# Second attention: the mask product moved ahead of the row scores, and VectorE's work for a later batch moved behind the second maximum

**Profiler page.** The page is one execution under the profiler, slowest core; times in us unless marked ns, Lnnn a source line. Parts: engine busy times, 40 slices in busy tenths (PEclk is TensorE's granted clock), DMA queues, the critical chain, the costliest instruction groups (busy, mean ns, idle before and its releaser), DMA issues.

```text
span 814.4 us, 15775 instructions
## 1 busy us (share of the span) xinstructions
PE 705.2 (87%) x5556; PEld 517.6 (64%) x5556; DVE 502.7 (62%) x1529; ACT 402.7 (49%) x1106; POOL 414.4 (51%) x567
## 2 busy tenths in 40 slices
PE   1899999899988856399974999999999995699998
PEld 1565665566545445288861677777777764578887
DVE  2566778987898894022214677778788876823322
ACT  1678866466666412223321566666666662222232
POOL 6512213421177556820007577777777634599930
PEclk9999999999999956789995899999999998689999
DMA  6400230000001000123421011100000000214433
GB/s 132 101 12 25 98 109 1 0 2 1 1 33 37 24 26 12 44 75 116 127 72 40 20 30 27 30 21 17 13 10 12 9 2 1 77 52 123 129 103 112
DMA packets 59546, 38.21 MB, mean 47 GB/s; under 512 B 10274, under 2 KB 54996, under 8 KB 59476
## 3 DMA queue, kind: packets, MB, share of 16 engines
q1 hardware_dynamic: 55380, 32.03, 14.4%
q0 software_dynamic: 4096, 5.28, 2.4%
HBM read 26.25 MB, written 14.16 MB: 50 GB/s over the span
## 4 chain that ended last, share of the span: by engine, by line
PE 62%; DVE 19%; ACT 9%; issue 4%; POOL 3%; DMA 2%; SPq 1%; POOLq 0%; DVEq 0%; ACTq 0%
PE ps L1190 9%; PE ps L1199 9%; PE ps L1261 5%; PE ps L1240 5%; PE ps L1244 4%; PE ps L1342 3%; ACT hT L720 3%; PE ps L1265 3%; DVE mxa L1814 2%; PE ps L1009 2%; PE ps L1024 2%; PE ps L1061 2%; PE ps L1395 2%; POOL rows L497 1%; DVE sT L1561 1%
## 5 line engine op out<-in xcount | busy, mean ns | idle before, releaser
L603 POOL DMA_INDIRECT yg<-res,slot_i x64 | 67.7, 1058 | 91.7 <-DMA res<-ye 75.5
L1814 DVE TENSOR_REDUCE mxa<-ps 128x8 f32<-128x960 f32 x64 | 73.7, 1152 | 43.2 <-PE ps L1244 43.0
L880 ACT ACTIVATE pT<-ps 120x1024 f32<-120x1024 f32 x64 | 65.6, 1025 | 68.1 <-PE ps L1265 68.1
L1199 PEld LDWEIGHTS ps<-w,hT 128*128 128x128 f32 x640 | 76.5, 192 | 5.1
L497 POOL DMA_INDIRECT rows<-hs,slot_i x64 | 66.0, 1032 | 22.2 <-issue 17.9
L1199 PE MATMUL ps<-w,hT 128*128 128x128 f32 x640 | 76.6, 275 | 0.0
L1240 PE MATMUL ps<-kb,qT 32*128 32x480 f32 x256 | 72.3, 640 | 4.9 <-DVE mxa L1814 4.6
L1261 PE MATMUL ps<-qT,kb 32*120 32x128 f32 x1024 | 73.6, 282 | 0.8 <-ACT nmr L897 0.8
L1261 PEld LDWEIGHTS ps<-qT,kb 32*120 32x120 f32 x1024 | 61.0, 180 | 9.1 <-ACT nmr L897 8.6
L620 POOL TENSOR_SCALAR nmh<-mk 128x480 bf16<-128x480 int32 x32 | 58.6, 1831 | 2.4
L1792 DVE TENSOR_SCALAR hT<-ps 128x320 f32<-128x320 f32 x32 | 15.7, 492 | 62.1 <-PE ps L1190 62.1
(11 more groups left out here) (270 smaller groups left out, 1845.2 us busy)
## 6 DMA issues: line engine op xcount, KB each, us to landing
res<-ye SPq DMA_DIRECT2D x16, 320.0 KB, 2.9
w<-in_L_ffn_W_dram SPq DMA_DIRECT2D x16, 256.0 KB, 3.5
c_s<-in_ctx_dram SPq DMA_DIRECT2D x12, 240.0 KB, 3.4
rows<-ye SPq DMA_DIRECT2D x8, 320.0 KB, 4.2
rowbuf<-rows SPq DMA_DIRECT2D x8, 320.0 KB, 4.0
yb<-res SPq DMA_DIRECT2D x8, 320.0 KB
xs<-in_x_dram SPq DMA_DIRECT2D x8, 256.0 KB, 6.9
w<-L_ffn_experts_inter_dram SPq DMA_DIRECT2D x8, 256.0 KB, 3.3
```

Source lines behind the costliest of these rows:

```text
L603: pool.indirect_dma_start(out=yg[v][:, k, :], out_offset=None, in_=res_d[0], in_offset=bass.IndirectOffsetOnAxis(ap=slot_i[:, k, b:b + 1], ...
L880: act.activation(pT[b % 2][0:M, 2 * half:2 * half + 2, :], ps[0:M, 2:4, :], ACT.Exp).then_inc(C["p"], 1)
L1199: last = pe.matmul(bank[6 + r // 4][:, (r % 4) * D:(r % 4 + 1) * D], hT[s][:, c, r * 128:(r + 1) * 128], w2[s][:, c, :], start=(c == 0 and ...
L1814: dve.tensor_reduce(mxa[b % 2][:, 8 * half:8 * half + 8].rearrange("p (g j) -> p g j", g=2), ps[:, 0:2, 0:HG * M].rearrange("p g (j m) -> ...
```

**Timings so far.**

- time, median of 3 runs: 815.74 us (814.76 to 817.16)
- profiled execution: its time, span: 816.28 us, 814.4 us
- TensorE busy: 705.2 us (87%)
- VectorE busy: 502.7 us (62%)
- ScalarE busy: 402.7 us (49%)
- GpSimd busy: 414.4 us (51%)
- row maxima (line 1814), first and last start: 440.5 us, 669.7 us
- row maxima, 64 of them, mean of one: 1152 ns
- mask products (line 1244), 128 of them: 38.6 us

**Reference program.**

```python
def _L1_xattn_ref(Q, K, V, mask, W_Q, W_K, W_V, W_O):
    ...
    q = _split_heads(Q @ W_Q.T)                # 16 heads of 8
    k = _split_heads(K @ W_K.T)
    v = _split_heads(V @ W_V.T)
    scores = jnp.einsum('bhqd,bhkd->bhqk', q, k) / jnp.sqrt(jnp.float32(DK))
    scores = jnp.where(mask == 0, -jnp.inf, scores)
    weights = jax.nn.softmax(scores, axis=-1)
    weights = jnp.nan_to_num(weights, nan=0.0)
    attn = jnp.einsum('bhqk,bhkd->bhqd', weights, v)
    attn = attn.transpose(0, 2, 1, 3).reshape(Q.shape[0], Q.shape[1], D)
    return attn @ W_O.T
...
x = x + _L0_xattn_ref(_layernorm(x, axis=-1), ctx_1024, ...)                  # slot attention, 3 rounds, GRU
x = x + _L0_ffn_ref(_layernorm(x, axis=-1), ...)                              # 8 experts, top 2
x = x + _L1_xattn_ref(_layernorm(x, axis=-1), ctx_1024, ctx_1024, mask, ...)  # the second attention
x = x + _L1_ffn_ref(_layernorm(x, axis=-1), ...)                              # 8 experts, top 2
```

**Patch.** On TensorE the mask product of a half becomes the first into its banks (start=True) and the strip product the second (stop=True). The waits for keys and queries go with the strip product. The row scores of a half are issued whole before the turned scores of the other batch, where the two were interleaved. On VectorE the second maximum of a step, the normalisation of batch n-4 and the writing of the negated maxima now come ahead of the sum and statistics of batch n+3. On GpSimd the power of batch n+3 comes behind the gathers of batch n+5 from step 0 on.

```diff
--- before.py
+++ after.py
@@ -592,7 +592,7 @@
                 if inside(b):
                     power1(b + 1, mvb[b % 2], pwb[b % 2], rsb[b % 2], "mv2", "pw2", "rr2")
                 b = n + 3
-                if inside(b):
+                if n < 0 and inside(b):
                     power1(b + 1, mva[b % 2], pwa[b % 2], rsa[b % 2], "mv", "pw", "rr")
                 b = n + 5
                 if inside(b):
@@ -603,6 +603,9 @@
                         pool.indirect_dma_start(out=yg[v][:, k, :], out_offset=None, in_=res_d[0],
                                                 in_offset=bass.IndirectOffsetOnAxis(ap=slot_i[:, k, b:b + 1], axis=0),
                                                 bounds_check=ROWS - 1, oob_is_err=False).then_inc(C[f"g{v}"], 16)
+                b = n + 3
+                if n >= 0 and inside(b):
+                    power1(b + 1, mva[b % 2], pwa[b % 2], rsa[b % 2], "mv", "pw", "rr")
                 b = n + 2
                 if inside(b) and b >= TURNS:
                     masks(b)
@@ -1229,20 +1232,21 @@
                 groups = (2 * half, 2 * half + 1)
                 if first:
                     if half == 0:
+                        pe.wait_ge(C["mb"], b + 1)
+                    if 2 * b + half > 0:
+
+                        pe.wait_ge(C["mx"], 2 * b + half)
+                    for g in groups:
+                        pe.matmul(bank[g % 2][:, 0:HG * M].rearrange("p (j g t) -> p j g t", j=HG, g=HG), ident_bf[:, :],
+                                  nmh[b % 4][:, 0, :, 2:32].unsqueeze(1).to_broadcast([128, HG, HG, 30]),
+                                  start=True, stop=False)
+                else:
+                    if half == 0:
                         pe.wait_ge(C["kb"], b + 1)
                         pe.wait_ge(C["qve"], b + 1)
-                        pe.wait_ge(C["mb"], b + 1)
-                    if 2 * b + half > 0:
-
-                        pe.wait_ge(C["mx"], 2 * b + half)
                     for g in groups:
                         rows = slice(32 * g, 32 * g + 32)
-                        pe.matmul(bank[g % 2][:, 0:HG * M], qT[b % TURNS][rows, :], kb[b % TURNS][rows, :, :].rearrange("p j m -> p (j m)"),
-                                  start=True, stop=False)
-                else:
-                    for g in groups:
-                        last = pe.matmul(bank[g % 2][:, 0:HG * M].rearrange("p (j g t) -> p j g t", j=HG, g=HG), ident_bf[:, :],
-                                         nmh[b % 4][:, 0, :, 2:32].unsqueeze(1).to_broadcast([128, HG, HG, 30]),
+                        last = pe.matmul(bank[g % 2][:, 0:HG * M], qT[b % TURNS][rows, :], kb[b % TURNS][rows, :, :].rearrange("p j m -> p (j m)"),
                                          start=False, stop=True)
                     last.then_inc(C["s"], 1)
 
@@ -1268,11 +1272,12 @@
             def round_of(n, half):
 
                 bt = n - 1 if half else n - 2
-                for first in (True, False):
-                    if inside(n):
-                        scores(n, half, first)
-                    if inside(bt):
-                        turned(bt, 1 - half, first)
+                if inside(n):
+                    scores(n, half, True)
+                    scores(n, half, False)
+                if inside(bt):
+                    turned(bt, 1 - half, True)
+                    turned(bt, 1 - half, False)
 
             def step(n):
                 round_of(n, 0)
@@ -1861,6 +1866,20 @@
                     dve.wait_ge(C["x3"], b4 + 1)
                     settle(dve.bn_stats(stb[b4 % 2][:, :], xs[:, b4, :]))
                     dve.bn_aggr(mvb[b4 % 2][:, :], stb[b4 % 2][:, :]).then_inc(C["mv2"], 1)
+                maxima(n, 1)
+                if inside(b4):
+                    dve.wait_ge(C["mv2"], b4 + 1)
+                    dve.wait_ge(C["rr2"], b4 + 1)
+                    dve.tensor_scalar(hs[:, b4, :], xs[:, b4, :], mvb[b4 % 2][:, 0:1], rsb[b4 % 2][:, :],
+                                      ALU.subtract, ALU.mult).then_inc(C["ln2"], 1)
+                if inside(n):
+                    top = mxa[n % 2][:, :].rearrange("p (g j) -> p g j", g=HG)
+                    put = nmh[n % 4][:, :, :, :].rearrange("p j g t -> p g j t")
+                    dve.wait_ge(C["mx"], 2 * n + 2)
+
+                    settle(dve.tensor_scalar(put[:, :, :, 0], top, -BIG / 10, -1.0, ALU.max, ALU.mult))
+                    dve.scalar_tensor_tensor(out=put[:, :, :, 1], in0=top, scalar=-BIG / 10, in1=put[:, :, :, 0],
+                                             op0=ALU.max, op1=ALU.add).then_inc(C["nm"], 1)
                 b = n + 3
                 if inside(b):
                     dve.wait_ge(C[f"g{b % TURNS}"], 32 * (b // TURNS + 1))
@@ -1869,20 +1888,6 @@
                     dve.wait_ge(C["x2"], b + 1)
                     settle(dve.bn_stats(sta[b % 2][:, :], xs[:, b, :]))
                     dve.bn_aggr(mva[b % 2][:, :], sta[b % 2][:, :]).then_inc(C["mv"], 1)
-                if inside(b4):
-                    dve.wait_ge(C["mv2"], b4 + 1)
-                    dve.wait_ge(C["rr2"], b4 + 1)
-                    dve.tensor_scalar(hs[:, b4, :], xs[:, b4, :], mvb[b4 % 2][:, 0:1], rsb[b4 % 2][:, :],
-                                      ALU.subtract, ALU.mult).then_inc(C["ln2"], 1)
-                maxima(n, 1)
-                if inside(n):
-                    top = mxa[n % 2][:, :].rearrange("p (g j) -> p g j", g=HG)
-                    put = nmh[n % 4][:, :, :, :].rearrange("p j g t -> p g j t")
-                    dve.wait_ge(C["mx"], 2 * n + 2)
-
-                    settle(dve.tensor_scalar(put[:, :, :, 0], top, -BIG / 10, -1.0, ALU.max, ALU.mult))
-                    dve.scalar_tensor_tensor(out=put[:, :, :, 1], in0=top, scalar=-BIG / 10, in1=put[:, :, :, 0],
-                                             op0=ALU.max, op1=ALU.add).then_inc(C["nm"], 1)
                 if n == 21:
                     late[0].first(C["lgev"], CALLS1[0][1])
                 elif n == 23:
```

More of the change, by code:

```diff
@@ L1231, in scores @@
                     if half == 0:
-                        pe.wait_ge(C["kb"], b + 1)
-                        pe.wait_ge(C["qve"], b + 1)
                         pe.wait_ge(C["mb"], b + 1)
@@ L1238, in scores @@
                     for g in groups:
-                        rows = slice(32 * g, 32 * g + 32)
-                        pe.matmul(bank[g % 2][:, 0:HG * M], qT[b % TURNS][rows, :], kb[b % TURNS][rows, :, :].rearrange("p j m -> p (j m)"),
+                        pe.matmul(bank[g % 2][:, 0:HG * M].rearrange("p (j g t) -> p j g t", j=HG, g=HG), ident_bf[:, :],
+                                  nmh[b % 4][:, 0, :, 2:32].unsqueeze(1).to_broadcast([128, HG, HG, 30]),
                                   start=True, stop=False)
                 else:
+                    if half == 0:
+                        pe.wait_ge(C["kb"], b + 1)
+                        pe.wait_ge(C["qve"], b + 1)
                     for g in groups:
-                        last = pe.matmul(bank[g % 2][:, 0:HG * M].rearrange("p (j g t) -> p j g t", j=HG, g=HG), ident_bf[:, :],
-                                         nmh[b % 4][:, 0, :, 2:32].unsqueeze(1).to_broadcast([128, HG, HG, 30]),
+                        rows = slice(32 * g, 32 * g + 32)
+                        last = pe.matmul(bank[g % 2][:, 0:HG * M], qT[b % TURNS][rows, :], kb[b % TURNS][rows, :, :].rearrange("p j m -> p (j m)"),
                                          start=False, stop=True)
```

**Predicted.** TensorE, almost without free time in the second attention's 7.24 us step, was the bound; 32 x 0.40 = 12.8 us, less 2 to 3 us for routing steps, plus a little at the start, gave about 11 us: 805 us, 799 to 811.

**Outcome.** Run time went down by 0.77%.

The changed kernel took 811.11 us (median of 6 runs, 808.38 to 811.93), against 816.45 us for the kernel before, run beside it. The ratio is 0.9923 with a 95% interval from 0.9901 to 0.9945. The kernel is faster by 0.77%, about 6.3 us, with the interval from 4.5 to 8.1 us. The profiled execution took 811.24 us, with a span of 809.4 us.

A forecast was written before the change was run, and what follows sets the result against it.

The forecast's parts named there:

- its sum: Second attention: 32 x 0.40 = 12.8 us, less 2 to 3 us, plus a little at the start: about 11 us gained.
- The cause of the gain: TensorE, second half of a step: mask product runs in the wait for the copied turned maxima, taking 0.40 us off each step.
- VectorE must keep up: VectorE, second attention: it idles 1.34 us in a step, needs about 5.9 us, and must not hold the shorter step.
- the late second maximum: VectorE: it ends just when the next scores want the banks; the move lets it start about 1 us sooner.
- GpSimd follows: GpSimd, second attention: its gathers no longer stand behind the later statistics, so it keeps up; no separate size given.
- the way to the slower side: VectorE and GpSimd's cycle becomes the bound, adding 0.2 us to each of 32 steps: 822 us; chance of slower 0.08.
- The first half of a step: TensorE, second attention: nothing is waited for there and the sum of the products stays the same.
- the steps with routing on VectorE: Second attention, steps from 21 on: VectorE also carries routing and can't shorten as much, costing 2 to 3 us of gain.

**Why the prediction was right in direction and its sum too high.**

**The cause of the gain, as forecast.** In the second half of a step the turned scores can't start until ScalarE has copied the turned maxima, and the mask product needs nothing of that. The claim was that it would run in this wait and take 0.40 us off each step. The undisturbed steps went from 7.24 to 6.85 us. The distance from the start of the turned scores to the last product fell from 1.49 to 1.06 us. With the mask product first only in the second half of a step, the step was 6.82 us and the kernel took 805.58 us (0.9854 of the kernel before, 0.9808 to 0.9901); with it first only in the first half, the step was 7.23 us and the kernel took 818.11 us (1.0017, 0.9991 to 1.0043). The cleanest comparison leaves VectorE and GpSimd as changed and moves the mask product of the second half alone: the step goes from 7.19 to 6.82 us and the time from 817.89 to 805.58 us. The main cause of the measured outcome is this hidden mask product: about 0.38 us in each undisturbed step, with the stage of the second attention 9.3 us shorter (225.5 to 216.2 us, from the first row maximum to the first one of the last step).

**VectorE must keep up, as forecast.** It was said that the late second maximum would hold the shorter step if it weren't moved. With TensorE's part alone the step stayed at 7.24 us, since the next mask product then waits 0.22 us for that maximum. That kernel took 814.53 us (0.9964, 0.9934 to 0.9994). With the moves on VectorE and GpSimd alone the step was 7.19 us and the time 817.89 us (1.0017, 0.9987 to 1.0047). The first brought nothing to an undisturbed step and the second 0.05 us, but together they brought 0.39.

**GpSimd follows, as forecast, and this is no trifle.** It was said that GpSimd follows because its gathers no longer stand behind the later statistics. With its reordering left out the step was 8.32 us and the kernel took 842.68 us. The loop of statistics, power and normalisation between VectorE and GpSimd, named as the way to the slower side at 0.2 us a step, is real, and that step is 1.1 us over the kernel before; the new place of the power behind the gathers is what keeps it off the path.

**The first half of a step, nearly as forecast.** The sum of the products was to stay the same. The new order there costs 0.03 us: the step is 6.85 us with both halves changed and 6.82 us with the second alone. The mask product has the full height of 128 rows and the strip products have 32. The strip products now start 0.50 us behind the start of the mask product (541.97 to 542.47), where a product of full height followed it after 0.42 us before (545.35 to 545.77). The Trainium skill, "TensorEngine Tiling (Array Packing)", section "Key Properties", says that a change between ways of dividing the array drains it. The 0.08 us agree with that; no run separates the drain from other causes. It costs little here, because the strip products bore a pause before as well: in the second half they started 0.40 us behind the start of the product of full height ahead of them (543.33 to 543.73), and the mask product in their old place starts 0.30 us behind it (541.67 to 541.97).

**The step that failed: taking the stage's gain for the kernel's.** The forecast was 805 us, with a range from 799 to 811, from 815.74 us before. The measured ratio of 0.9923 makes 809.5 us of that, and the changed kernel itself took 811.11 us: the slow end of the range. The sum was 12.8 us (32 x 0.40), less 2 to 3 us for the steps with routing on VectorE, about 11 us. The stage gave 9.3 us in one trace and 9.5 us in another (225.5 to 216.2 and 216.0), which is 1.5 to 1.7 us less. Between the first maxima lie 31 distances and not 32, at 0.38 us and not 0.40, which makes 11.8 us. The last ten steps gained 2.3 us together, about 1.5 us less than ten undisturbed ones, and the first five 1.1 us, about 0.8 us less than five undisturbed ones. The new order on VectorE and GpSimd isn't free in the last ten: with TensorE's products in the old order it made them 1.2 us longer (73.1 to 74.3 us).

But the measured gain was 6.3 us (4.5 to 8.1), and 8.6 us (6.5 to 10.6) when the changed kernel was run again. The term that was missing is what lies outside the stage. In the first trace the first row maximum came 2.5 us later than in the kernel before, and in the second 0.5 us (443.0 and 441.0 against 440.5 us), so those 2.5 us don't repeat; in the other kernels it came between 438.2 and 441.9. From the first maximum of the last step to the end there were 150.2 and 149.9 us instead of 148.4. Of these 1.8 and 1.5 us, 1.6 and 1.2 us are the first 12 products of the second experts: 6.56 and 6.12 us instead of 4.97. They begin as far behind that maximum as before (49.9 and 50.4 us, before 50.1), so it isn't the way to them that grew. In the first trace they ran at a granted clock of 0.50 (the 1.2 GHz level) from 710 to 715 us. With TensorE's part of the change alone, at a granted clock of 1.00 (2.4 GHz), they took 3.49 us. TensorE's idle time around their start doesn't tell the two apart: of the 5 us window in which they begin it was busy for 3.35 us at half clock (705 to 710 us), and for only 2.38 us at full clock (710 to 715 us, in the kernel with TensorE's part alone). The Trainium skill, "TensorE: Matmul & The Clock Gate", section "What's actually happening", says that the point where the clock rises differs from run to run of the same kernel. The 6.56 and 6.12 us of the same kernel agree with that.

**What stays open.** No run shows why the clock stayed low for longer in both traces of the changed kernel. The 12 products took 6.06 us in the kernel without GpSimd's reordering, 4.91 to 5.05 us in the three that keep TensorE's old order in at least one half, and 3.49 us with TensorE's part alone, which has the new order in both. Two traces don't show whether the changed kernel always loses there. So one cannot say how much of the 5.5 us between the changed kernel and the one with only its second half changed (811.11 against 805.58 us, measured beside 816.45 and 817.42 us for the kernel before) is its doing: their stages differ by 1 us.

**What to carry to other kernels.**

Look for a product that needs nothing of what its neighbours wait for, and put it in front of the wait. In an accumulating bank the order of the products is free, so a mask can be the first as well as the last. Before counting such a gain, walk the loop through the engines that release the banks: TensorE's order alone left the step at 7.24 us, and the right order on VectorE with the old one on GpSimd made it 8.32. Count the gain of a stage for that stage only; what lies behind it begins at another moment and may meet another clock. And measure a stage between marks that the change doesn't move within a step: by the second maximum the stage had gained 10.1 us, by the first 9.3.

**What the runs showed of the hardware that I had not expected.**

The same 12 products at the start of a stage took from 3.49 to 6.56 us in eight traces (3.49, 4.91, 4.91, 4.97, 5.05, 6.06, 6.12 and 6.56). The shortest ran at a granted clock of 1.00, the longest at 0.50. Differences of 2 to 3 us between traces of this kernel outside the stage that was changed are of that size.

A row maximum over two banks took 1.13 to 1.16 us in every kernel, whatever ran beside it (1.151 to 1.159 us in the changed kernel). Other instructions on VectorE were not so even. One normalisation of 128x128 (the tile ha) took 0.74 us in the trace of TensorE's part alone and 0.34 us in the changed kernel, and in the trace with only the second half changed it took 0.34 us in one step and 0.73 in the next. GpSimd's mask instruction ran beside all but the last 0.08 us of it in the first of these traces (543.13 to 544.96, the normalisation from 544.30) and beside all of it in the second (540.88 to 542.78, from 542.00), so that alone doesn't explain the difference, and no run here tells what does. The next instruction started 0.25 or 0.26 us behind it each time, so not all of the longer duration is time that VectorE lost: up to the start of the next statistics it was 0.80 us in the first trace and 0.58 in the second.
